# A language-model block on one core: an order of its own for each engine, shared PSUM banks, and scores computed once

### Which function is being tuned?

```python
fourier = a_n[ids] * cos(ang) + b_n[ids] * sin(ang)
base = fourier @ proj_w.T + proj_b
h = einsum('bsd,bsde->bse', base, rule_transform[token_rules[ids]])      # 100 rules
h = h + attention(layernorm(h))            # 8 heads, causal, softmax
# the memory layer, on n = layernorm(h)
q = (n @ Wq).reshape(b, n, 8, 64) * 64 ** -0.5
scores, index = product_key_top16(n @ Wq_pk, pk_keys)   # of 64 x 64 pairs, for each head
w = softmax(scores)
k = sum(w * keys_table[index]); v = sum(w * values_table[index])         # 16 rows of a 4096-row table per head
h = h + (softmax(causal(q @ k.T)) @ v) @ Wo
```

### Which lines change?

- There is no common list any more. Each work item is a step with a length, a planned place, the steps it needs, the buffers it takes and those it gives back; `arrange` plays them through at build time and writes down an order for each engine and the buffer of each result. A semaphore wait is made for each dependency.
- Three banks `X` are shared by all short results, whichever engine reads them; two banks `XS` are for scores; one is for the values, one for the dense heads and one for the rules.
- Scores are computed once, for two heads at a time: one head on rows 0 to 63 of the array, one on rows 64 to 127. VectorE adds the causal mask, writes the scores to SBUF and takes the running minimum of their negatives in one instruction. ScalarE exponentiates them there with a running sum. TensorE transposes the probabilities, ScalarE copies them to one of two slots (`PT`), and the values go to output rows 0 to 63 and 64 to 127. The column of ones behind the values goes.
- The sums of the rules use two halves of 256 columns in the same way.
- Two of eight heads (`ND = 2`) are dense. For each of 32 chunks of the table TensorE selects exponents, ScalarE takes Exp, VectorE clamps, TensorE multiplies by the chunk, which is loaded from HBM again for each tile.
- The gathers have four slots of eight rows instead of five; both halves of a head are added in one go.

```diff
-    ND = 0
+    ND = 2
-    SLOTS = 5
+    SLOTS = 4
-    NXA = 3
+    NX = 3
+    NE = 3
+    NSS = 16
...
+    room = dict(X=NX, XS=1, SS=NSS, PT=NPT, Z=1, ZT=2, LEAST=4, G=SLOTS, Q1=1, Q2=1, X2=1, X2T=RX, H0=2, H1=RH, XG=XGROUPS,
+                PKS=1, RING=RING, E=NE, TAB=TAB_SLOTS, DT=1, ACC=1, RACC=1, ROW=1, M=NM, EMB=2, RULES=2)
...
-    plan, placed = [], set()
...
+        def begin(engine):
+            full = set()
+            for entry in sorted(able[engine]):
...
+                    able[engine].remove(entry)
+                    order[engine].append(name)
+                    idle.discard(engine)
+                    events.append((now + length, number[name], name, False))
+                    return True
+            return False
...
-        XA, XD, Z, SUM, ACC = bank[0:3], bank[3:5], bank[5], bank[6], bank[7]
+        XS, X, Z, ACC, RACC = bank[0:2], bank[2:2 + NX], bank[5], bank[6], bank[7]
...
+                        for e in range(2):
+                            rows = slice(e * D, (e + 1) * D)
+                            q, keys = (q1[rows, p, :], x1T[rows, at:at + n]) if att == 1 else (q2[rows, p, :], k2T[rows, p, at:at + n])
+                            last = nc.tensor.matmul(XS[e][:, 0:n], q, keys, start=True, stop=True)
...
+                            V.tensor_tensor_reduce(SS[:, at:at + n * P], XS[e][:, 0:n * P], add, -1.0,
+                                                   least[:, k, e, c - 1:c] if c else -LOWEST, ALU.add, ALU.min,
+                                                   least[:, k, e, c:c + 1]).then_inc(s_max, 1)
...
+                            nc.scalar.activation(p, p, ACT.Exp, bias=least[:, at, e, chunks(g[1]) - 1:chunks(g[1])], scale=-1.0,
+                                                 accum_out=sums[:, at, e:e + 1]).then_inc(s_exp, 1)
...
+                                last = nc.tensor.transpose(dst[:, (2 * i + e) * P:(2 * i + e + 1) * P], SS[:, at:at + P], ident[:])
...
+                        nc.scalar.copy(PT[:, slot["pt", *g, j], 0:width], X[slot["tr", *g, j]][:, 0:width]).then_inc(s_xa, 1)
...
+                                last = nc.tensor.matmul(Z[e * D:(e + 1) * D, 0:P], v, PT[:, at, (2 * i + e) * P:(2 * i + e + 1) * P],
+                                                        start=t == 0, stop=t == blocks(u) - 1)
...
+                        for r in range(TOPK):
+                            n = (u * NG + h) * 2 + r // HALF
+                            last = nc.tensor.matmul(dst[:, 0:2 * D], ident[:], G[:, n % SLOTS, r % HALF, :],
+                                                    start=r == 0, stop=r == TOPK - 1)
...
+                        for part in range(1, 4):
+                            nc.tensor.matmul(dst[:, 0:W], sel[:, c, :], dT[:, part, :], start=part == 1, stop=part == 3)
+                        nc.tensor.matmul(dst[:, W:2 * W], sel[:, c, :], dT[:, 0, :], start=True, stop=True).then_inc(s_x, 1)
...
+                            last = nc.tensor.matmul(ACC[:, cols], E[:, n % NE, cols], tab[:, n % TAB_SLOTS, d, :],
+                                                    start=c == 0 and d == 0, stop=c == CHUNKS - 1, skip_group_check=True)
```

More of the change, by code:

```diff
@@ L97, in lm_block @@
     chunks = lambda u: (blocks(u) + BLK - 1) // BLK
[L98 to L163, removed]
@@ L197, in lm_block @@
-    for g in range(GROUPS):
[L198 to L213, removed]
@@ new lines, in arrange, with fits @@
+    def arrange():
+        order = {e: [] for e in ("PE", "ACT", "DVE", "POOL", "SP")}
+        left = {name: len(s[2]) for name, s in steps.items()}
+        then = {name: [] for name in steps}
+        number = {name: n for n, name in enumerate(steps)}
+        for name, s in steps.items():
+            for other in s[2]:
+                then[other].append(name)
+        free = {pool: list(range(n)) for pool, n in room.items()}
+        held, slot, given, giver = {}, {}, {}, {}
+        able = {e: [] for e in order}
+        idle = set(order)
+        events = []
+        now = 0.0
+        def fits(pool, size):
+            if size == 1:
+                return free[pool][:1]
+            at = next((a for a in sorted(free[pool]) if all(a + k in free[pool] for k in range(size))), None)
+            return [] if at is None else list(range(at, at + size))
+        def begin(engine):
+            full = set()
+            for entry in sorted(able[engine]):
+                name = entry[2]
+                length, _, _, takes, _, _ = steps[name]
+                found = []
+                for pool, key, *size in takes:
+                    parts = fits(pool, size[0] if size else 1) if pool not in full else []
+                    if not parts:
+                        if pool == "SS":
+                            full.add(pool)
+                        break
+                    found.append((pool, key, parts))
+                else:
+                    for pool, key, parts in found:
+                        for part in parts:
+                            free[pool].remove(part)
+                        held[key] = (pool, parts)
+                        slot[key] = parts[0]
+                        given[key] = giver.get((pool, parts[0]))
+                    able[engine].remove(entry)
[4 more added lines that the diff above has]
+            return False
+        for name, n in left.items():
+            if not n:
+                able[name[0]].append((steps[name][1], number[name], name))
+        while any(len(able[e]) for e in order) or events:
+            while any([begin(e) for e in order if e in idle and able[e]]):
+                pass
+            event = min(events)
+            events.remove(event)
+            now, _, name, landed = event
+            if not landed:
+                idle.add(name[0])
+                events.append((now + steps[name][5], number[name], name, True))
+                continue
+            for key in steps[name][4]:
+                pool, parts = held.pop(key)
+                for part in parts:
+                    free[pool].append(part)
+                    giver[pool, part] = name
+            for other in then[name]:
+                left[other] -= 1
+                if not left[other]:
+                    able[other[0]].append((steps[other][1], number[other], other))
+        assert sum(len(o) for o in order.values()) == len(steps)
+        return order, slot, given
@@ L249, in lm_block @@
+    order, slot, given = arrange()
+    no, count = {}, {}
+    for engine, names in order.items():
+        for name in names:
+            what = name[1]
+            if what in (X_STEPS if engine == "PE" else X_DONE.get(engine, ())):
+                what = "bank"
+            count[engine, what] = no[name] = count.get((engine, what), 0) + 1
     with ExitStack() as ctx:
@@ L312, in lm_block @@
         pks = sb("pks", [P, NP, NKEYS])
-        work = sb("work", [P, NP * NKEYS])
         sv = sb("sv", [P, NP, TOPK])
@@ L397, in _ @@
                 sp.wait_ge(s_zero, 1)
-                load(Wq[0:D, :], wq)
-                load(WX2[0:D, :, 0:D], wo.rearrange("(h d) e -> d h e", h=H))
+                load(MQ[by_x2, :], wq)
+                heads = wo.rearrange("(c r d) e -> r d c e", r=2, d=D)
                 for r in range(2):
-                    load(projT[D:D1, r * D:(r + 1) * D], proj_b.unsqueeze(0))
+                    load(WX2[r * D:(r + 1) * D, :, r * D:(r + 1) * D], heads[r])
+                for r in range(2):
+                    load(projT[D:D + 1, r * D:(r + 1) * D], proj_b.unsqueeze(0))
             @setup.gpsimd
@@ L459, in _ @@
                 act.wait_ge(s_wP, 1)
-                nc.scalar.copy(M1[0:D, :, 0:D], bank[0][0:D, :].rearrange("p (n e) -> p n e", e=D))
-                nc.scalar.copy(WX1[0:D, :, 0:D], bank[1][0:D, :].rearrange("p (n e) -> p n e", e=D))
+                nc.scalar.copy(MQ[by_x1, :], bank[0][0:D, :])
+                for r in range(2):
+                    rows = slice(r * D, (r + 1) * D)
+                    nc.scalar.copy(WX1[rows, :, rows], bank[1][rows, 0:PAIRS * D].rearrange("p (n e) -> p n e", e=D))
                 for n in range(2):
-                    last = nc.scalar.copy(A[0:D, n * 512:(n + 1) * 512], bank[2 + n][0:D, :])
+                    last = nc.scalar.copy(A[n * D:(n + 1) * D, :], bank[2 + n][n * D:(n + 1) * D, :])
                 last.then_inc(s_wPs, 1)
@@ L595, in _ @@
                 for e in range(2):
                     pool.wait_ge(s_emb[e], 16 * 3 * U // 2)
-                for slot in range(SLOTS):
-                    pool.wait_ge(s_g[slot], 16 * HALF * len(range(slot, U * NG * 2, SLOTS)))
+                for n in range(SLOTS):
+                    pool.wait_ge(s_g[n], 16 * HALF * len(range(n, U * NG * 2, SLOTS)))
             @block.scalar
@@ new lines, in _ @@
+                        act.wait_ge(s_x, no["PE", "ra", g])
+                        nc.scalar.copy(fT[0:D, :], X[slot["ra", g]][0:D, :]).then_inc(s_xa, 1)
```

(136 more changed lines are left out.)

998 lines of the change are left out of this document (469 added, 529 removed).

### What does the profiler show before the change?

How to read it: one execution, slowest core, us unless ns; L and a number is a source line. 1 busy time by engine, 2 the same in 40 slices (tenths; PEclk the granted TensorE clock), 3 DMA queues, 4 the chain that set the end, 5 groups by cost and what they waited for, 6 DMA issues and landing times. The chain is left out here.

```text
span 6047.0 us, 75222 instructions
## 1 busy us (share of the span) xinstructions
PE 5256.0 (87%) x24537; PEld 3365.2 (56%) x24537; DVE 2747.1 (45%) x11062; ACT 2262.0 (37%) x6491; POOL 4048.9 (67%) x4209
## 2 busy tenths in 40 slices
PE   4688989987998889999897788899789989899788
PEld 1345445554556564576663454555546656657666
DVE  3555544445445345444453345444454444445321
ACT  0224333442444342444432342444324434444333
POOL 1367747677577776567772774777757777776773
PEclk8689988998899899999998888899889989899889
DMA  6012211122112122112121121111212112121221
GB/s 135 26 49 53 58 38 51 45 53 62 40 51 53 49 53 56 39 48 54 50 53 29 50 53 44 52 49 46 54 46 53 52 53 53 53 53 49 53 53 27
DMA packets 265627, 307.66 MB, mean 51 GB/s; under 512 B 198420, under 2 KB 198548, under 8 KB 265236
## 3 DMA queue, kind: packets, MB, share of 16 engines
q0 software_dynamic: 134144, 270.82, 17.1%
q10 hardware_dynamic: 65568, 16.78, 1.2%
q1 hardware_dynamic: 65524, 15.25, 1.2%
HBM read 301.52 MB, written 17.83 MB: 53 GB/s over the span
## 5 line engine op out<-in xcount | busy, mean ns | idle before, releaser
L591 POOL DMA_INDIRECT G<-kv_table,row_u x4096 | 3954.1, 965 | 1830.1 <-issue 1220.9
L1117 DVE TENSOR_REDUCE mx<-bank 128x1 f32<-128x512 f32 (+3 forms) x1152 | 709.3, 623 | 1894.6 <-PE bank L752 862.1
L685 ACT ACTIVATE G<-G,weight 128x128 f32<-128x128 f32 x4096 | 1248.1, 390 | 514.4 <-DMA G<-kv_table,row_u 513.9
L637 ACT ACTIVATE PT<-bank 128x512 f32<-128x512 f32 x1088 | 645.6, 595 | 2083.9 <-PE bank L788 1017.5
L873 PE MATMUL bank<-G,ident 128*128 128x128 f32 x8192 | 1120.7, 296 | 221.1 <-ACT G L685 221.0
L873 PEld LDWEIGHTS bank<-G,ident 128*128 128x128 f32 x8192 | 1086.8, 210 | 402.4 <-ACT G L685 255.7
L752 PE MATMUL bank<-x1T,q 65*128 65x512 f32 (+3 forms) x1280 | 681.8, 640 | 110.6 <-ACT q L620 96.0
L759 PE MATMUL bank<-k2T,q 128*128 128x512 f32 (+3 forms) x1280 | 577.4, 554 | 64.6 <-issue 43.6
L802 PE MATMUL bank<-PT,x 128*65 128x512 f32 x1088 | 585.1, 624 | 33.0 <-ACT PT L637 33.0
L806 PE MATMUL bank<-PT,v 128*65 128x128 f32 x4352 | 581.9, 279 | 31.8 <-ACT PT L637 31.8
L806 PEld LDWEIGHTS bank<-PT,v 128*65 128x65 f32 x4352 | 510.6, 142 | 169.7 <-issue 87.5
(11 more groups left out here) (185 smaller groups left out, 3658.3 us busy)
## 6 DMA issues: line engine op xcount, KB each, us to landing
G<-kv_table,row_u POOLq DMA_INDIRECT x4096
rule_buf<-in_L_tok_rule_transform SPq DMA_DIRECT2D x160, 80.0 KB, 2.6
kv_table<-in_L_ffn_keys_table ACTq DMA_DIRECT2D x1, 8192.0 KB, 32.5
kv_table<-in_L_ffn_values_table ACTq DMA_DIRECT2D x1, 8192.0 KB, 62.8
out_rows<-obuf SPq DMA_DIRECT2D x32, 32.0 KB
e_a<-in_L_tok_a_n,ids POOLq DMA_INDIRECT x32, 2.5
e_b<-in_L_tok_b_n,ids POOLq DMA_INDIRECT x32, 2.5
rule_i<-in_L_tok_token_rules,ids POOLq DMA_INDIRECT x32, 2.4
```

Of the source, the lines that this page charges most:

```text
L591: pool.indirect_dma_start(G[:, n % SLOTS, r, :], None, kv_table, bass.IndirectOffsetOnAxis(ap=row_u[:, u % RING, c:c + 1], axis=0),).then_ ...
L637: nc.scalar.activation(PT[:, n % NPT, :], src[:, :], ACT.Exp).then_inc(s_xar, 1)
L685: last = nc.scalar.mul(G[:, slot, r, :], G[:, slot, r, :], weight[:, u % RING, h, at:at + 1])
L1117: V.tensor_reduce(dst, src[:, 0:n * P], AX, ALU.max, negate=single).then_inc(s_xdr, 1)
```

### How long did it take before?

| | before |
|---|---|
| device time, median of 3 | 6041.1 us |
| profiled execution | 6048.82 us, span 6047.0 us |
| mean granted clock of TensorE | 0.909 of full speed |
| TensorE (PE) busy | 5256.0 us, 87% |
| GpSimd (POOL) busy | 4048.9 us, 67% |
| VectorE (DVE) busy | 2747.1 us, 45% |
| ScalarE (ACT) busy | 2262.0 us, 37% |
| scores with queries on the partitions, L752 and L759 | 681.8 and 577.4 us |
| scores again, transposed, L782 and L785 | 603.2 and 599.2 us |
| their bf16 additions, L788 and L791 | 213.4 and 50.7 us |
| values, L802 and L806 | 585.1 and 581.9 us |
| sum of gathered rows, L873 | 1120.7 us |
| rules, L844 | 399.3 us |

### Did it help?

Change in run time: -21.5%.

The kernel takes 4744.9 us (median of 4 runs, 4735.14 to 4751.44) against 6044.5 us for the kernel before on the same chip: a ratio of 0.785 (95% interval 0.7825 to 0.7868), 1,300 us less.

What follows compares the result with a forecast made beforehand. TensorE was taken to bound the old kernel and GpSimd the new one: start, 3072 gathers, embeddings, change of sequence and tail gave 4,380 us, plus 7% for waits, so 4,690 us, range 4,400 to 5,150.

Steps and rivals of the forecast that it cites:

- The main cause: TensorE, busy 5256.0 of 6047.0 us, bounds the old kernel; relieved, it leaves GpSimd's 3072 gathers, 3,880 us, as the longest.
- Pairs on half of the array mostly overlap: On TensorE, scores, values and rule sums come as half-array pairs and mostly overlap, saving about 1,260 us of 2,850.
- TensorE's busy time: TensorE's removed work, pair savings and added transposes and dense products were summed to near 3,800 us.
- The new terms: Work added on TensorE: 4352 transposes 580 us, the dense heads' second product 560 us, their bf16 selection about 600 us.
- GpSimd's chain: On GpSimd: start 217 us, gathers 3,880, embedding gathers 100, change of sequence 100, tail 85; 4,380 us.
- the 7%: Added to GpSimd's 4,380 us for waits among engines in fixed orders, on three shared banks, with 1024 dense rounds.
- GpSimd becomes the longest: With TensorE near 3,800 us and VectorE about 3,500, GpSimd's 4,380 us would be the longest.
- Three engines between 80 and 90% busy: Across the new kernel, three engines this busy in fixed orders would not keep to GpSimd's 4,380 us.
- The way to slower: Pairs don't overlap, TensorE needs 5,050 us and waits over 1,000 us, ending near 6,150 us; chance of slower 0.04.

### Why was the prediction right, and where its terms were not?

The time was forecast as 4,690 us, 4,400 to 5,150; measured were 4,744.9 us. The reading was that TensorE bounds the old kernel, that the new one relieves it by more than the dense heads cost, and that GpSimd's gathers then become the longest chain.

**The main cause holds.** The kernel is 1,300 us faster because two heads by a dense product leave out 1,024 of 4,096 gathers at 1.26 to 1.29 us each, and because the rest of the change makes room for that product on TensorE. The new kernel without dense heads takes 5,643.7 us, the old one with them 6,414.0 us, both together 4,744.9 us, neither 6,044. So the dense heads cost 370 us in the old kernel and give 899 us in the new one. The rest of the change gives 400 us without them and 1,669 us with them. That TensorE has to be relieved is plain from its busy time in the old kernel with dense heads: 5,787.9 us, more than the new kernel takes in all. It is not enough by itself: with all of the relief but in one common, hand-placed order the kernel took 6,507.2 us. The rest of the change holds both, the relief and the order, and no run parts them against a good common list.

**"Pairs on half of the array mostly overlap" holds.** It was forecast to save 1,260 us of 2,850 (the rows before add up to 2,825). The same rows are 1,656 us after, 1,169 us less. Scores and values alone cover 1,394 us on two halves and 2,361 us with both heads on the same half (the engine's total differs by 957 us), and without the overlap the kernel took 5,580.4 us, 836 us more. The Trainium skill, "TensorE: Matmul & The Clock Gate", Part 3 on packing small matmuls, says that products on different parts of the array run at the same time. By that rule, the trace agrees: the two records of a pair of values start 7 ns apart, and 4,352 records cover 368.7 us on two halves and 606.0 us on the same half, each lasting 289 and 282 ns.

**TensorE's busy time was forecast too low.** Its sum was put near 3,800 us; it is 4,231.9. In sums of rows, transposes took 698 us and not 580, the second product of the dense heads 691 and not 560, and the two rows of their selection 801 (517.3 and 283.4) and not 600: 450 us over together. The pairs saved 91 us less than forecast, and the sum of gathered rows fell by 76 us more. But these rows overlap at their edges, by 830 us in all before and 774 us after. So they show on which side the miss of 432 us lies, and not how it divides: the selection, for one, covered 629.7 us when its two rows are taken together, close to the 600. The new terms but the selection were priced at 0.134 us a record, from the values of the kernel before, where eight records mostly come in a row. In that row and in the transposes' row records start 0.109 us apart and the last lasts 0.27 us, but transposes come four in a row, so that the last one's length weighs more, 0.160 us a record. The forecast also took the clock as given, and it rose from 0.909 to 0.963 of full speed: busy time multiplied by it is 4,778 us before and 4,075 after, so by that measure TensorE's work fell by less than its busy time did.

**GpSimd's chain was sized well but for its waits.** Forecast were 217 us of start, 3,880 us of gathers, 100 us of embeddings, 100 us at the change of sequence and 85 us of tail, 4,380 us, and 7% (310 us) on top for the engines' waits for one another. Measured were 210.5 us of start, 3,955 us of gathers (the mean gather rose from 1.263 to 1.287 us), 486 us between them and 92 us of tail. The 486 us are one wait of 187.1 us at the change of sequence, 175 us in 75 other waits for the sum of gathered rows, 59 us for other products of TensorE, and some 64 us of embeddings. What the 7% had to cover came to about 360 us. It was a round share put on without a working, so that the time came within 55 us of the forecast is in part luck.

**"GpSimd becomes the longest" is half of it.** With 158 us of TensorE's busy time taken out of the selection the kernel gained 75 us; with 957 us put in it lost 836 us. TensorE and GpSimd both hold the kernel after. What was called the longest chain still waits for the other engine at single places. Three engines between 80 and 90% busy were expected: TensorE is at 89%, VectorE at 70% (3,318 us against 3,500 forecast), ScalarE at 59% (2,804 against 2,700), and GpSimd's gathers with their issue gaps take 83%.

**The way to slower did not come, and each of its two conditions was tried.** It asked for pairs that do not overlap and for fixed orders that make TensorE wait over 1,000 us. Pairs overlap; without overlap of scores and values TensorE is busy for 5,188 us (5,050 forecast) and the kernel is still 7.7% faster than before. In the kernel after TensorE is idle for 511 us. With the same work in one common, hand-placed order it is idle for 1,711 us, and that alone makes the kernel 7.5% slower than before. That the orders from a simulated schedule would hold on the chip was assumed, not argued: TensorE ended up 89% busy under them.

What stays open: how much of the gain is the simulated order against a good hand-placed one, and what each of the two parts of TensorE's relief, scores once and half-array pairs of the rules, is worth alone. How TensorE's miss of 432 us divides over its terms is open as well.

### What carries over to other kernels?

When two engines are near their limit, moving work from one to the other pays only if the receiving one has room: test the move alone, the rest of the change alone and both, since here the same move costs 370 us or gives 899 us. Rows of a profile that overlap cannot be added or taken off in full: here three rows of 1,492 us had TensorE to themselves for 914 us. Two float32 products that contract over 64 rows or write 64 partitions belong on the two halves of the array, where a pair covered about 0.6 of the time. Where three or four engines hand small pieces to each other, the order in which each takes its steps can undo all that was saved in work, as a poor list did here: time it as a part of its own.

### What did the runs show of the hardware?

- TensorE's busy time depends on the clock that it is granted. The same 33,353 instructions were busy for 4,231.9 us at a mean granted clock of 0.963 and for 4,795.9 us at 0.841, when waits took 26% of the span instead of 11%. Busy time multiplied by the clock is 4,075 and 4,033 us, about 1% apart: for these two runs that product compares the work better than the busy time. Without dense heads, idle for 30% of the span, the mean clock was 0.817.
- A gather's cost hardly moved with the load around it: 1.263 us (4,096, before), 1.263 us (new kernel, no dense heads), 1.287 us in the kernel after, where VectorE is busy for 70% of the span instead of 45% and a second queue moves 149.53 MB instead of 15.25 MB. In the old kernel with dense heads, with the same 149.53 MB and VectorE busy for 54%, it was 1.269 us.
- Two products on two halves of the array start 7 ns apart; on the same half the records of the values start 109 ns apart. One record lasts 0.27 us at the least in both cases, so a row's busy time per record depends on how many come in a row.
- A 128x128 float32 transpose by TensorE stands in the records as one instruction, and the next starts 0.109 us later; a product by the identity of the same size stands as two, 0.112 us apart. Back to back a transpose thus takes half of such a product. By busy time they are 0.160 us (697.8 us for 4,352, mostly four in a row) and 0.249 us (764.8 us for 3,072, 32 records in a row).
